# A two-layer perceiver kernel: value products of layer 1 in groups of three steps, batch 1's values projected earlier

## The chip, the core and the metric

The kernel runs on one core of a Trainium2 chip. The metric is the device time in microseconds (us) of one execution. Engines: TensorE (PE; its weight loads are listed as PEld), VectorE (DVE), ScalarE (ACT), GpSimd (POOL) and SyncE (SP), which here only starts transfers.

## What is computed

Two layers, each a cross attention from 4 x 128 queries to a context of 4 x 2048 rows, a self attention over the 128 queries, and a mixture of experts; 16 heads of width 8, float32. Layer 1's cross attention has a mask. Cut to what matters here, with `layernorm` ahead of each block and biases left out:

```python
q = split_heads(x @ Wq);  k = split_heads(ctx @ Wk);  v = split_heads(ctx @ Wv)
scores = einsum('bhqd,bhkd->bhqk', q, k) / sqrt(8)
scores = where(mask == 0, very_negative, scores)          # layer 1 only
x = x + merge_heads(einsum('bhqk,bhkd->bhqd', softmax(scores), v)) @ Wo
x = x + self_attention(x)
x = x + experts(x)                                        # 8 routed, top 2, and shared ones
```

## The kernel before

A cross attention of one batch is done in two halves of 8 heads, and each half in 16 steps (`kt`) of 128 context rows. `n` counts batches through both layers: 0 to 3 in layer 0, 4 to 7 in layer 1. There are 128 steps a layer. A step is:

- `score` (L1082, L1086), in two banks of 4 heads: keys times queries into one of two score tiles `pS` (128 x 1024). In layer 1 a product with the mask's bias comes first in each bank (L1082).
- `exp` (L1395) on ScalarE: the exponential of the score tile into a probability buffer, 128 x 1024 floats.
- `pv` (L1097, helper `values`): 16 float32 matmuls a step that multiply probabilities with values into the sums `pO`. Each makes 9 output rows and stands at one of four 32-row positions; the trace counts two records for a matmul, so a step is x16 and two steps are x32.

The score of a step waits until the exponential of two steps ago has emptied its tile; the exponential waits until the value products that read its probability buffer last are done. `home` gives the buffer: four of them a layer, `p_sb` and in layer 0 `mbf`, in layer 1 the first 2048 columns of `ctx_sb` (batch 0's context, by then used).

Each half needs a shift, the maximum of its scores, before its first score. It is found a half ahead: `max` (L1030) multiplies 512 keys of one head into one of three tiles (`pT`, `pX`), VectorE takes the maximum (L1684; in layer 1 L1686, with the mask), 32 of these a half; then `xmax` (L1706), a turn on TensorE (`xshift`, L1052) and the shift rows on VectorE (L1713). In the order lists, `N` stands for the next of these in a fixed sequence.

The three tiles also serve, in the order of their claims, every projection (`key`, `val`, L991 and L1018), the stacks of queries and keys (`xstack`, `stq`, `stk`, L1060, tiles of 32 output rows, copied by ScalarE or VectorE) and the small products of the self attention. `val` projects a quarter of a batch's values (8 records on TensorE), and ScalarE copies it into `v_sb` (L1377), which has room for two batches.

Between the layers (`MIDDLE`) stand layer 0's experts: `up0` (L1213), a gelu on ScalarE (L1482), `down0` (L1229), a weighing on VectorE (L1842), first for batches 0 and 1, then for 2 and 3. Within the second group stand the keys of batch 1 of layer 1 and layer 1's first maxima. The first group's hidden values use the half of `v_sb` that batch 1's values need; POOL's `fill ones` puts its column of ones back (L2009).

The order is written out by hand. `PLAN` is opening, steps of layer 0, middle, steps of layer 1, ending; `steps` lists scores and value products, and `AFTER` says what follows which of them. Every engine walks the same `PLAN` and does its part in that order, so the order of items is the order of each queue. In `steps`, after each odd step of a half, the value products of the steps three and two back follow.

Of the kernel before, what the change touches and what calls it, by code (L numbers as in the profile page):

```python
# [22 lines left out]
B, T, D, H, S2 = 4, 128, 128, 16, 2048  # L23
# [96 lines left out]
def max_steps():  # L120
# [95 lines left out]
    ('score', 1, 0, 3, 0): [N],  # L216
    ('score', 1, 0, 3, 1): [N],
# [37 lines left out]
    ('score', 1, 1, 6, 1): [N],  # L255
    ('score', 1, 1, 7, 0): [N],
# [16 lines left out]
    ('score', 1, 1, 15, 1): [N],  # L273
    ('pv', 1, 1, 13): [('val', 2, 3)],
# [4 lines left out]
    ('pv', 1, 1, 15): [('split', 3, 0), ('key', 3, 1), ('split', 3, 1)],  # L279
    ('score', 2, 0, 2, 0): [('take', 1)],  # L280
    ('score', 2, 0, 2, 1): [N, N],
# [58 lines left out]
    ('score', 2, 1, 14, 1): [('val', 3, 2), N, ('val', 3, 3), N],  # L340
    ('score', 2, 1, 15, 0): [N],
# [9 lines left out]
    ('score', 3, 0, 3, 1): [('xturn', 2), ('stk', 0, 2), N],  # L351
    ('pv', 3, 0, 0): [('stk', 0, 3)],
# [5 lines left out]
    ('pv', 3, 0, 3): [('stk', 0, 5)],  # L358
# [25 lines left out]
    ('score', 3, 1, 6, 1): [('apv', 0, 1), ('swapk', 1)],  # L384
    ('score', 3, 1, 7, 1): [('val', 4, 3)],
# [26 lines left out]
    ('score', 4, 0, 7, 1): [N],  # L412
    ('pv', 4, 0, 5): [('turn', ('x', 2))],
# [12 lines left out]
    ('score', 4, 0, 13, 1): [N],  # L426
    ('pv', 4, 0, 11): [('xstack', 2, 3)],
# [13 lines left out]
    ('score', 4, 1, 3, 1): [N],  # L441
# [1727 lines left out]
```

## Time and profile before

| | |
|---|---|
| median of three runs | 788.79 us (788.47 to 793.91) |
| the profiled execution, its own time | 790.6 us |
| its span, first to last instruction | 788.8 us |
| TensorE busy | 739.8 us, 94% of the span |
| VectorE busy | 590.3 us, 75% |
| ScalarE busy | 448.1 us, 57% |
| mean granted TensorE clock | 0.978 of 2.4 GHz |

In the profile, layer 0's steps run from about 49 to 296 us, the middle to 416 us, layer 1's steps to about 695 us, and the ending to the end. Busy time is not time on the path: matmuls are pipelined, so a matmul's own 0.38 us covers a good part of the next one, and the distance from start to start is what one costs in a full queue. "issue" as a releaser means that the engine waited for nothing that the profile shows.

### The profile page before, as it was taken

Reading aid. Unit: us, or ns where it says so; the run is one execution under the profiler, and the core shown is the slowest. Engines: PE = TensorE matmul, PEld = TensorE weight load, DVE = VectorE, ACT = ScalarE, POOL = GpSimd, SP = SyncE. Lnnn points to the kernel's source line nnn. Section 1 sums busy time; section 2 is a strip of 40 time slices with the busy share of each in tenths; the row PEclk is TensorE's granted clock in tenths of the full one; section 3 lists DMA queues with packets and bytes.
Section 4 is the critical chain, followed back from the end, with each engine's and each line's share of the span. In section 5 each row is a group of like instructions: output and inputs, shape, how many; then the busy total and the mean of one; then the engine's idle time right before and its main releaser. Section 6 shows DMA issues by size and latency. Waiting matters only on the chain.

```text
span 788.8 us, 20465 instructions
## 1 busy us (share of the span) xinstructions
PE 739.8 (94%) x8219; PEld 479.0 (61%) x8219; DVE 590.3 (75%) x1475; ACT 448.1 (57%) x633; POOL 106.1 (13%) x116
## 2 busy tenths in 40 slices
PE   7989999999999999986989999999999999988888
PEld 3235665755576866664764566556656666755566
DVE  7988888888989555545688976887799777466655
ACT  4337676675675775655534555655655656745332
POOL 3611011021100013206003000300121000110000
PEclk9989999999999999998998999999999999999979
DMA  7643504504551000361006400262055210000000
GB/s 264 137 85 56 94 16 69 95 2 81 83 213 42 2 11 3 63 124 48 1 10 102 105 2 2 52 122 45 1 104 86 96 45 2 2 1 1 2 7 8
DMA packets 17088, 45.05 MB, mean 57 GB/s; under 512 B 6923, under 2 KB 7819, under 8 KB 16139
## 3 DMA queue, kind: packets, MB, share of 16 engines
q1 hardware_dynamic: 14979, 35.59, 22.8%
q0 software_dynamic: 1152, 4.19, 1.8%
q10 hardware_dynamic: 864, 3.96, 1.3%
q8 instruction: 66, 1.08, 0.6%
q14 instruction: 27, 0.22, 0.1%
HBM read 18.30 MB, written 0.26 MB: 24 GB/s over the span
## 4 chain that ended last, share of the span: by engine, by line
PE 74%; DVE 15%; issue 4%; ACT 2%; DMA 2%; POOL 1%; SPq 1%; DVEq 0%; ACTq 0%; POOLq 0%
PE pO L1097 13%; PE pS L1086 12%; PE pT L1030 7%; PE pS L1082 7%; PE pX L1030 4%; PE pT L1229 3%; PE pS L1213 3%; DVE mx L1684 3%; PE pT L1018 3%; DVE mx L1699 2%; PE pT L991 2%; PE pS L1246 2%; PE pT L1060 2%; PE pS L991 1%; PE pX L991 1%
## 5 line engine op out<-in xcount | busy, mean ns | idle before, releaser
L1395 ACT ACTIVATE p_sb<-pS 128x1024 f32<-128x1024 f32 x136 | 137.3, 1024 | 99.3 <-PE pS L1086 97.4
L1086 PE MATMUL pS<-qst,big 128*128 128x256 bf16 x1024 | 191.3, 274 | 0.1
L1086 PEld LDWEIGHTS pS<-qst,big 128*128 128x128 bf16 x1024 | 96.3, 98 | 87.7 <-issue 19.9
L1686 DVE CUSTOM_DVE_ANT_0 pT<-pT,mbf 128x512 f32<-128x512 f32 x167 | 115.1, 706 | 26.2 <-PE pT L1030 24.5
L1030 PE MATMUL pT<-big,qst 96*128 96x512 bf16 x320 | 123.4, 388 | 4.5 <-DVE qst L1713 1.4
L1684 DVE TENSOR_REDUCE mx<-pT 128x1 f32<-128x512 f32 x153 | 100.6, 684 | 14.5 <-PE pT L1030 13.4
L1082 PE MATMUL pS<-identb,mbf 128*128 128x512 bf16 x256 | 98.7, 386 | 0.1
L1395 ACT ACTIVATE ctx_sb<-pS 128x1024 f32<-128x1024 f32 x64 | 65.4, 1025 | 45.1 <-PE pS L1086 45.0
L1395 ACT ACTIVATE mbf<-pS 128x1024 f32<-128x1024 f32 x64 | 64.0, 1024 | 27.3 <-PE pS L1086 27.0
L1686 DVE CUSTOM_DVE_ANT_0 pX<-pX,mbf 128x512 f32<-128x512 f32 x89 | 62.9, 707 | 17.6 <-PE pX L1030 16.9
L1097 PE MATMUL pO<-p_sb,v_sb 128*9 128x128 f32 x2048 | 69.4, 273 | 0.0
L1030 PE MATMUL pX<-big,qst 96*128 96x512 bf16 x160 | 62.2, 389 | 2.2 <-DVE mx L1684 0.7
L1097 PEld LDWEIGHTS pO<-p_sb,v_sb 128*9 128x9 f32 x2048 | 50.0, 90 | 17.4 <-issue 15.5
L1684 DVE TENSOR_REDUCE mx<-pX 128x1 f32<-128x512 f32 x71 | 48.5, 684 | 5.6 <-PE pX L1030 4.6
L1970 POOL TENSOR_TENSOR kf<-kf,kp 128x512 f32<-128x512 f32 x14 | 16.5, 1182 | 237.3 <-ACT kf L1368 237.1
L1213 PE MATMUL pS<-xnt,big 128*128 128x256 f32 x144 | 41.1, 392 | 2.2 <-ACT p_sb L1395 1.4
L1030 PEld LDWEIGHTS pT<-big,qst 96*128 96x128 bf16 x320 | 31.2, 98 | 19.0 <-DVE mx L1684 4.0
L1493 ACT ACTIVATE ctx_sb<-pS 88x256 f32<-88x256 f32 x40 | 15.1, 381 | 40.9 <-PE pS L1246 36.7
L1686 DVE DVE_READ_ACCUMULATOR2_ANT mx<- 128x1 f32 x256 | 35.9, 140 | 0.2
L1082 PEld LDWEIGHTS pS<-identb,mbf 128*128 128x128 bf16 x256 | 25.3, 99 | 16.3 <-issue 12.9
L1097 PE MATMUL pO<-mbf,v_sb 128*9 128x128 f32 x1024 | 35.1, 273 | 0.0
L1097 PE MATMUL pO<-ctx_sb,v_sb 128*9 128x128 f32 x1024 | 34.9, 273 | 0.0
(279 smaller groups left out, 1207.2 us busy)
## 6 DMA issues: line engine op xcount, KB each, us to landing
big<-kp SPq DMA_DIRECT2D x384, 64.0 KB, 2.4
mraw<-in_mask POOLq DMA_DIRECT2D x8, 512.0 KB, 5.3
ctx_sb<-in_ctxt ACTq DMA_DIRECT2D x3, 1024.0 KB, 7.0
big<-in_w1t SPq DMA_DIRECT2D x1, 2304.0 KB
big<-in_w2t SPq DMA_DIRECT2D x1, 2304.0 KB
big<-in_wgu SPq DMA_DIRECT2D x1, 1760.0 KB
ctx_sb<-in_ctxt SPq DMA_DIRECT2D x4, 256.0 KB, 5.9
big<-in_wd SPq DMA_DIRECT2D x1, 880.0 KB
```

Source lines behind the costliest of these rows:

```text
L991: mm_(tile[:, cols], w, rhs, start=True, stop=True).then_inc(ready, 1)
L1018: ins = mm_(tile[:, i * 128:(i + 1) * 128], ctx_sb[:, a:a + 128], wx("wv"), start=True, stop=True)
L1030: mm_(tile[:, :], qst[0:SHIFT, b, p, h % 2, :], kst[kst_no(n, half)][0:SHIFT, pair, kc * 512:(kc + 1) * 512], start=True, stop=True).then_ ...
L1082: mm_(o, mb[:, n % 2, k], identb[:, None, :].to_broadcast([128, 4, 128]), start=True, stop=False, skip_group_check=True)
L1086: ins = mm_(o[:, i * 256:(i + 1) * 256], kst[kst_no(n, half)][:, p, k], qst[:, b, half * PU + p, :, :], start=(layer == 0), stop=True, ski ...
L1097: ins = mm_(out[32 * j:32 * j + VW, (g0 + g) * 128:(g0 + g + 1) * 128], vt[:, 4 * (g0 + g) + j, :], p[:, i, (4 * g + j) * 128:(4 * g + j + ...
L1213: mm_(tile[:, 0:256], w1_sb[:, ORDER0[i], k * 128:(k + 1) * 128], xnt[:, columns(FG[0][g])], start=True, stop=True)\
L1229: ins = mm_(tile[:, j * 128:(j + 1) * 128], hid0[g][i % 2][:, k, j * T:(j + 1) * T], w2_sb[:, ORDER0[i] * C0 + k, :], start=(j == 0 and k ...
L1395: nc.scalar.activation(p[:, i, :], tile[:, :], ACT.Exp).then_inc(free, 1)
L1684: v.tensor_reduce(mx[:, h, kc:kc + 1], tile[:, :], AX.X, ALU.max).then_inc(free, 1)
L1686: v.tensor_tensor_reduce(tile[:, :], tile[:, :], mb[:, n % 2, kc * 512:(kc + 1) * 512], 1.0, -3e38, ALU.add, ALU.max, mx[:, h, kc:kc + 1]) ...
L1970: order.step(g.tensor_tensor(f, f, kp[:, 0, ks], ALU.subtract))
```

## The change

All `PLAN` items stay; none is added or dropped.

- `steps`: in layer 0 the value products follow two steps at a time, as before; in layer 1 three at a time, counted through both halves of a batch (ten groups of three and one of two). A group follows the score that is two steps behind its last step.
- `home`, `more_p`, `prob`: layer 1 has six probability buffers: `p_sb` and the first 4096 columns of `ctx_sb`. The second 2048 are batch 1's context.
- `MIDDLE`: the four `val 5` (batch 1 of layer 1) stand among the second group's experts, ahead of layer 1's first probabilities; before, they stood in steps of batches 4 and 5. ScalarE waits for `fill ones` before their first copy. `exp table` follows the last maxima.
- `AFTER`, `OPENING`, `ENDING`: many items stand at other places; `stk 4,0` (with its copy) follows the last value product.

```diff
@@ AFTER
-    ('score', 4, 1, 10, 1): [N, ('val', 5, 0)],
+    ('score', 4, 1, 10, 1): [N],
...
-    ('score', 4, 1, 12, 1): [('val', 5, 1), N, N],
+    ('pv', 4, 1, 9): [N, N],
...
-    ('score', 5, 0, 0, 1): [N, ('val', 5, 3), ('key', 6, 0)],
+    ('score', 5, 0, 0, 1): [N, ('key', 6, 0)],
...
-    ('score', 6, 1, 9, 0): [N, ('stq', 3, 2)],
-    ('score', 6, 1, 9, 1): [N],
-    ('pv', 6, 1, 7): [('stq', 3, 3)],
+    ('pv', 6, 1, 5): [N, ('stq', 3, 2)],
+    ('pv', 6, 1, 7): [('stq', 3, 3), ('stq', 3, 4)],
...
-    ('score', 7, 1, 15, 1): [('stk', 4, 0)],
-    ('pv', 7, 1, 14): [('take', 7), ('fill', 'ka3', 1)],
@@ OPENING
-    ('val', 0, 0), ('val', 0, 1), ('val', 0, 2), ('val', 0, 3), ('warm', 6), ('xstack', 0, 0), ('xstack', 0, 1), ('xstack', 0, 2), ('xstack', 0, 3),
+    ('val', 0, 0), ('val', 0, 1), ('val', 0, 2), ('val', 0, 3), ('warm', 1), ('warm', 6), ('xstack', 0, 0), ('xstack', 0, 1), ('xstack', 0, 2),
...
@@ MIDDLE
+    ('xstack', 1, 5), N, ('up0', 1, 4, 0), ('up0', 1, 4, 1), N, ('down0', 1, 3, 2), ('down0', 1, 3, 3), ('val', 5, 0), N, ('up0', 1, 4, 2), N,
+    ('up0', 1, 4, 3), ('xstack', 1, 6), ('up0', 1, 5, 0), ('up0', 1, 5, 1), N, ('down0', 1, 4, 2), N, ('down0', 1, 4, 3), ('up0', 1, 5, 2),
+    ('up0', 1, 5, 3), N, ('xstack', 1, 7), ('up0', 1, 6, 0), N, ('up0', 1, 6, 1), N, ('down0', 1, 5, 2), ('down0', 1, 5, 3), ('up0', 1, 6, 2), N,
+    ('val', 5, 1), ('up0', 1, 6, 3), ('val', 5, 2), ('up0', 1, 7, 0), N, N, ('up0', 1, 7, 1), ('down0', 1, 6, 2), N, ('down0', 1, 6, 3),
+    ('val', 5, 3), ('up0', 1, 7, 2), N, ('up0', 1, 7, 3), N, N, N, ('up0', 1, 8, 0), ('fill', 'kst', 1), ('up0', 1, 8, 1), N, ('down0', 1, 7, 2), N,
+    ('down0', 1, 7, 3), N, ('up0', 1, 8, 2), ('up0', 1, 8, 3), N, N, ('down0', 1, 8, 2), N, ('down0', 1, 8, 3), N, N, N, N, N, N, N, ('exp table',),
@@ ENDING
-    ('xturn', 7), ('up1', 0, 0, 0), ('up1', 0, 0, 1), ('xback', 7), ('xout', 7), ('stats', ('a', 5)), ('amax', 1, 2, 0), ('up1', 0, 1, 0),
+    ('stk', 4, 0), ('take', 7), ('fill', 'ka3', 1), ('xturn', 7), ('up1', 0, 0, 0), ('up1', 0, 0, 1), ('xback', 7), ('xout', 7), ('stats', ('a', 5)),
@@ steps
-    for u in range(2 * B):
-        for kt in range(KT):
-            out += [("score", layer * B + u // 2, u % 2, kt, bank) for bank in range(2)]
-            if kt % 2:
-                done = [divmod(u * KT + kt - back, KT) for back in (3, 2)]
-                out += [("pv", layer * B + v // 2, v % 2, k) for v, k in done if v >= 0]
-    out += [("pv", layer * B + LAST, 1, kt) for kt in (KT - 2, KT - 1)]
+    every = [(layer * B + b, half, kt) for b in range(B) for half in range(2) for kt in range(KT)]
+    groups = [every[i + 2 * KT * b:min(i + 2 + layer, 2 * KT) + 2 * KT * b] for b in range(B) for i in range(0, 2 * KT, 2 + layer)]
+    for i, (n, half, kt) in enumerate(every):
+        out += [("score", n, half, kt, bank) for bank in range(2)]
+        while groups and every.index(groups[0][-1]) == i - 2:
+            out += [("pv", *step) for step in groups.pop(0)]
+    out += [("pv", *step) for group in groups for step in group]
@@ home
-    _, n, _, kt = key
-    return ("p_sb", ("mbf", "ctx")[n // B])[kt % 4 // 2], kt % 2
+    layer, n = divmod(key[1], B)
+    step = ((2 * n + key[2]) * KT + key[3]) % (6 if layer else 4)
+    return (("p_sb", "mbf"), ("p_sb", "ctx0", "ctx1"))[layer][step // 2], step % 2
@@ program
-        more_p = [t.rearrange("p (i t) -> p i t", i=2) for t in (mbf[:, :], ctx_sb[:, 0:S2])]
+        more_p = [t.rearrange("p (i t) -> p i t", i=2) for t in (mbf[:, :], ctx_sb[:, 0:S2], ctx_sb[:, S2:2 * S2])]
@@ ScalarE, val
                     if n >= 2:
                         act.wait_ge(*weighed(("x", n - 2, 1, KT - 1)))
+                    if n == B + 1:
+                        act.wait_ge(filled, FILLED["fill", "ones", 0] + 1)
```

## Rows read from the trace of the kernel before

**Rows 1.** The page: busy us (share of the span) xinstructions, whole execution.
```profile
PE 739.8 (94%) x8219; PEld 479.0 (61%) x8219; DVE 590.3 (75%) x1475; ACT 448.1 (57%) x633; POOL 106.1 (13%) x116
```

**Rows 2.** The page: the chain that ended last, by engine and by line.
```profile
PE 74%; DVE 15%; issue 4%; ACT 2%; DMA 2%; POOL 1%; SPq 1%; DVEq 0%; ACTq 0%; POOLq 0%
PE pO L1097 13%; PE pS L1086 12%; PE pT L1030 7%; PE pS L1082 7%; PE pX L1030 4%; PE pT L1229 3%; PE pS L1213 3%; DVE mx L1684 3%; PE pT L1018 3%; DVE mx L1699 2%; PE pT L991 2%; PE pS L1246 2%; PE pT L1060 2%; PE pS L991 1%; PE pX L991 1%
```

**Rows 3.** Stretches of 10 us in layer 1: busy us (x instructions), PEclk, DMA share, GB/s.
```profile
436.00:446.00 10.00, 10.00 (x118) 5.55 (x116) 9.86 (x31) 5.73 (x7) 0.53 (x1) 1.00 0.70 157
...
536.00:546.00 10.00, 10.00 (x121) 6.86 (x118) 6.21 (x18) 4.69 (x5) 0.00 (x0) 1.00 0.29 49
```

**Rows 4.** TensorE's waits, 425 to 700 us: us in total, times, longest us.
```profile
PE pX L1143 <- DVE on L1769: 1.1, 1, 1.1
PE pT L1129 <- ACT o_sb L1403: 0.8, 1, 0.8
```

**Rows 5.** TensorE in order of time, 560 to 600 us: start us, us, what.
```profile
572.04 0.38 PE L1082 MATMUL pS<-identb,mbf 128*128 128x512 bf16 x1
572.26 0.38 PE L1086 MATMUL pS<-qst,big 128*128 128x256 bf16 x2
572.47 0.38 PE L1030 MATMUL pX<-big,qst 96*128 96x512 bf16 x1
572.78 1.06 PE L1097 MATMUL pO<-p_sb,v_sb 128*9 128x128 f32 x32
573.78 0.39 PE L1082 MATMUL pS<-identb,mbf 128*128 128x512 bf16 x1
...
580.43 0.62 PE L1097 MATMUL pO<-p_sb,v_sb 128*9 128x128 f32 x16
580.99 0.39 PE L1030 MATMUL pT<-big,qst 96*128 96x512 bf16 x1
```

**Rows 6.** TensorE in order of time, 437 to 455 us.
```profile
440.47 0.40 PE L1060 MATMUL pT<-qp,pick 128*32 128x256 bf16 x4
440.80 0.39 PE L1030 MATMUL pX<-big,qst 96*128 96x512 bf16 x1
...
441.77 1.06 PE L1097 MATMUL pO<-p_sb,v_sb 128*9 128x128 f32 x32
442.65 0.39 PE L1060 MATMUL pT<-qp,pick 128*32 128x256 bf16 x4
442.98 0.39 PE L1082 MATMUL pS<-identb,mbf 128*128 128x512 bf16 x1
```

**Rows 7.** TensorE in order of time, 470 to 486 us.
```profile
472.76 1.05 PE L1018 MATMUL pT<-ws_x,ctx_sb 128*128 128x128 f32 x8
473.65 0.38 PE L1082 MATMUL pS<-identb,mbf 128*128 128x512 bf16 x1
```

**Rows 8.** Stretches between the layers and at layer 1's start, columns as in rows 3.
```profile
396.00:402.00 6.00, 6.00 (x43) 5.04 (x43) 4.07 (x13) 2.07 (x5) 0.00 (x0) 1.00 0.01 3
402.00:414.00 12.00, 9.69 (x59) 7.05 (x57) 10.65 (x34) 4.29 (x8) 0.00 (x0) 1.00 0.07 12
414.00:424.00 10.00, 8.62 (x30) 3.67 (x31) 7.72 (x21) 2.05 (x2) 6.92 (x1) 0.66 0.63 104
```

**Rows 9.** All engines in order of time, 395 to 425 us.
```profile
412.69 0.73 DVE L1686 CUSTOM_DVE_ANT_0 pX<-pX,mbf 128x512 f32<-128x512 f32 x1
...
414.57 1.23 DVE L1713 TENSOR_TENSOR qst<-pT,cst 32x1024 bf16<-32x1024 bf16 x1 [0.40 <-PE pT L1052]
...
416.08 0.38 PE L1082 MATMUL pS<-identb,mbf 128*128 128x512 bf16 x1
```

**Rows 10.** ScalarE in order of time, 687 to 697 us.
```profile
688.34 1.94 ACT L1395 ACTIVATE p_sb<-pS 128x1024 f32<-128x1024 f32 x2 [0.25 <-PE pS L1086]
...
694.23 0.25 ACT L1444 CAST mbf<-pT 96x128 bf16<-96x128 f32 x1
695.32 0.59 ACT L1403 COPY o_sb<-pO 128x512 f32<-128x512 f32 x1 [0.84 <-PE pO L1097]
```

**Rows 11.** Line 1377, ScalarE's copies of projected values: duration ns min/median/max.
```profile
L1377 ACT COPY v_sb<-pT x22: 579/587/592, 97.9 to 628.0; 128x512 f32<-128x512 f32 x22
```

**Rows 12.** Line 2009, POOL's refill of the ones: duration ns, first and last start.
```profile
L2009 POOL MEMSET v_sb<- x1: 558/558/558, 362.4 to 362.4; 128x256 f32 x1
```

More of the change, by code:

```diff
@@ L272 @@
     ('score', 1, 1, 15, 0): [N, N],
-    ('score', 1, 1, 15, 1): [N],
-    ('pv', 1, 1, 13): [('val', 2, 3)],
+    ('pv', 1, 1, 13): [N, ('val', 2, 3)],
     ('score', 2, 0, 0, 0): [N],
@@ L278 @@
     ('score', 2, 0, 1, 1): [N],
-    ('pv', 1, 1, 15): [('split', 3, 0), ('key', 3, 1), ('split', 3, 1)],
-    ('score', 2, 0, 2, 0): [('take', 1)],
-    ('score', 2, 0, 2, 1): [N, N],
+    ('pv', 1, 1, 15): [('split', 3, 0), ('take', 1), ('key', 3, 1)],
+    ('score', 2, 0, 2, 1): [('split', 3, 1), N, N],
     ('score', 2, 0, 3, 0): [N],
@@ L339 @@
     ('score', 2, 1, 14, 0): [N],
[L340 to L341 removed]
+    ('score', 2, 1, 14, 1): [('val', 3, 2), N, ('val', 3, 3), N, N],
     ('score', 2, 1, 15, 1): [N],
@@ L411 @@
     ('score', 4, 0, 7, 0): [N],
-    ('score', 4, 0, 7, 1): [N],
-    ('pv', 4, 0, 5): [('turn', ('x', 2))],
+    ('pv', 4, 0, 5): [N, ('turn', ('x', 2))],
     ('score', 4, 0, 8, 0): [N],
@@ L425 @@
     ('score', 4, 0, 13, 0): [N],
-    ('score', 4, 0, 13, 1): [N],
-    ('pv', 4, 0, 11): [('xstack', 2, 3)],
+    ('pv', 4, 0, 11): [N, ('xstack', 2, 3)],
     ('score', 4, 0, 14, 0): [N],
@@ L482 @@
     ('score', 5, 0, 7, 0): [('xback', 4), N],
-    ('score', 5, 0, 7, 1): [('mask', 2, 0), N],
-    ('pv', 5, 0, 5): [('mload', 5)],
+    ('pv', 5, 0, 5): [('mask', 2, 0), N, ('mload', 5)],
     ('score', 5, 0, 8, 0): [N],
@@ L531 @@
     ('score', 5, 1, 15, 0): [N, N],
-    ('score', 5, 1, 15, 1): [N],
-    ('pv', 5, 1, 13): [('val', 6, 2), ('val', 6, 3)],
+    ('pv', 5, 1, 13): [N, ('val', 6, 2), ('val', 6, 3)],
     ('score', 6, 0, 0, 0): [N],
@@ L536 @@
     ('score', 6, 0, 1, 0): [N],
-    ('score', 6, 0, 1, 1): [('take', 5), N],
+    ('pv', 5, 1, 15): [('take', 5), N],
     ('score', 6, 0, 2, 0): [N, ('split', 7, 0), ('key', 7, 1)],
@@ L604 @@
     ('score', 6, 1, 15, 0): [N],
-    ('score', 6, 1, 15, 1): [N],
-    ('pv', 6, 1, 13): [('val', 7, 2), ('val', 7, 3)],
+    ('pv', 6, 1, 13): [N],
     ('score', 7, 0, 0, 0): [('fill', 'ka', 1), N],
@@ L609 @@
     ('score', 7, 0, 1, 0): [N],
-    ('score', 7, 0, 1, 1): [N],
-    ('pv', 6, 1, 14): [('stk', 3, 0)],
-    ('pv', 6, 1, 15): [('take', 6)],
+    ('pv', 6, 1, 15): [N, ('stk', 3, 0), ('take', 6)],
     ('score', 7, 0, 2, 0): [N],
@@ L650 @@
     ('score', 7, 1, 8, 1): [('aturn', 1, 1)],
-    ('score', 7, 1, 9, 1): [('stq', 4, 0)],
-    ('pv', 7, 1, 6): [('stq', 4, 1)],
+    ('pv', 7, 1, 7): [('stq', 4, 0), ('stq', 4, 1)],
     ('score', 7, 1, 10, 0): [('aback', 1, 1)],
@@ L698 @@
+    ('apply', ('x', 1)), ('turn', ('x', 1)), ('key', 5, 0), ('xq', 1), ('key', 5, 1), ('split', 5, 0), ('route', 0, 1), ('xstack', 1, 0),
+    ('key', 5, 2), ('fill', 'ones', 0), ('mask', 0, 1), ('xstack', 1, 1), ('split', 5, 1), ('gt', 1), ('key', 5, 3), ('down0', 1, 0, 2),
+    ('xstack', 1, 2), ('xstack', 1, 3), ('mload', 2), ('down0', 1, 0, 3), ('up0', 1, 1, 2), ('up0', 1, 1, 3), N, N, ('up0', 1, 2, 0),
     ('split', 5, 2), ('split', 5, 3), ('up0', 1, 2, 1), N, ('down0', 1, 1, 2), ('down0', 1, 1, 3), ('up0', 1, 2, 2), ('up0', 1, 2, 3), N,
```

222 lines of the change are left out of this document (90 added, 132 removed), and 15 rows, old and new, of tables (ENDING, MIDDLE).

## The prediction

> **What bounds the kernel now.** I read the busy times first: TensorE is busy for 94% of the span, VectorE for 75%, ScalarE for 57% [rows 1]. Then the chain of waits: three quarters of the chain that ended last are TensorE's, first its value products (L1097), score products (L1086, L1082) and maximum chunks (L1030) [rows 2]. Neither view says what a change in one stage is worth, so I cut layer 1 into stretches of 10 us: there TensorE is busy for 10.00 of 10, while VectorE goes from 9.86 early in the layer to 6.21 later [rows 3]. From 425 to 700 us, nearly all of layer 1, TensorE's waits for another engine are four, 2.4 us in all; the two longest are shown [rows 4]. So layer 1 is one queue of TensorE work, and what is taken out of this queue is gained nearly whole, except in its first 30 us, where VectorE is full too. Last I read TensorE's instructions in order of time, to price a step by the distance from its start to the next start.
>
> **Part 1, the grouping.** It removes no matmul: 128 steps of 16 value products in layer 1 stay. What can fall is the price of turning from scores to value products and back. In [rows 5] a start follows a start after 0.21 us (572.26 to 572.47), but the value products begin 0.31 us after the matmul ahead of them: 0.10 to go in. Two steps take 1.00 us to the next start, one step 0.56: a step costs 0.44, and 0.12 is paid once per run, to come out. A run of value products costs 0.21 us beside its work.
>
> How many runs go? Counting both orders as the code writes them out (score steps, the grouping, and the entries of `AFTER`), runs of value products with no other TensorE step inside fall in layer 1 from 70 to 47: not to 44, since some maxima, stacks and projections stand inside a group. By that count the gain is 23 x 0.21 = 4.8 us. But before the change many runs stand next to a stack (`xstack`, `stq`, `stk`; 128x32 tiles), and there the exit isn't paid: in [rows 6] the two steps from 441.77 take 0.88 = 2 x 0.44, and the stack behind them takes the same 0.33 us as a stack that stands alone (440.47). What costs is the turn from full-width to narrow output tiles, whichever product makes it. The Trainium skill, in TensorEngine Tiling (Array Packing), section Key Properties, speaks against the count of runs too: changing the tiling mode, and not just the tile, drains TensorE. By this rule layer 1 would gain 8 x 0.21 = 1.7 us and not 4.8; the trace agrees, with 0.88 against 1.00 us.
>
> I count entries into narrow tiles (value products, stacks, turned maxima): layer 1 goes from 80 to 72, because stacks that stood beside the pairs now stand alone. Layer 0 goes from 82 to 83, the stretch between the layers from 23 to 24, opening and ending stay at 6 and 8. Net -6 x 0.21 = **-1.3 us**. Bounds: -0.3, if the drains that go lie in layer 1's first 30 us or where VectorE is as late; -4.8, if each run pays.
>
> The two more buffers remove a wait that isn't there: ScalarE's exponentials wait for scores, and TensorE's list of waits has no probability in it [rows 4]. Nothing; bound on the gain 0.3.
>
> **Part 2, batch 1's values.** Each of the four projections (`val 5`) takes 0.89 us of TensorE's time in layer 1 (472.76 to 473.65 in [rows 7]), with no idle around it: **-3.6 us** there. It is paid again where they go. Between 396 and 402 us TensorE is busy for 6.00 of 6 among the experts, and then from 402 to 414 VectorE is, 10.65 of 12, which works off the maxima whose last one releases the shift of layer 1's first scores [rows 8]. `val 5,0` goes in at about 393 us, the others at about 398 to 402: behind them every maximum chunk comes later by 0.89 to 3.56 us. VectorE has only 12 - 10.65 = 1.35 us of idle to make it up, and some of that is the short chain of maximum, negation and shift (0.73 and 1.23 us in [rows 9]) ahead of the first score at 416.08. Taken back 0.4: **+3.2 us**. Bounds: 3.6, nothing hidden; 0, all under VectorE's tail. I stay near the upper end, since the row in which they stand has a full TensorE.
>
> Four ScalarE copies of 0.59 us move with them [rows 11], into a stretch in which ScalarE is busy for 2.07 of 6 us [rows 8]. Behind a copy that is late stand the gelus, and behind those the next expert's second product; with ScalarE two thirds idle this costs nothing, without that cover 0.59 each. ScalarE's new wait for the refilled ones is over long before: POOL's memset starts at 362.4 and takes 0.56 us [rows 12]. No DMA moves; SP's key loads are released by the last expert's product and start as much later as that ends; they are for the half-batch after the one that starts then. POOL's mask load only changes places with a stack's product.
>
> **Part 3, the ends of layer 1.** `stk 4,0` now stands behind the last value product. On ScalarE its copy (0.25 us) and its stack come ahead of the copy of the sums at 695.32 [rows 10]; what waits for that is the last batch's output. About 0.25 + 0.2 for the stack, less what VectorE's router would have held up anyway: **+0.3 us**; bounds 0 and 0.7.
>
> Three scores in a row press on two score tiles. Half a step's scores take 0.43 us (572.04 to 572.47 in [rows 5]), a step 0.86, and exponentials follow each other after 0.92 (two in 1.94) [rows 10]. With two maximum chunks of 0.21 a step takes 1.28 us: no wait. In the last half of batch 3 no maxima are left, and the group of steps 4 to 6 stands behind two `attend` products that also need exponentials. There the third score waits for the first's exponential: that is done after 0.86 + 0.16 (a matmul's 0.38 less its 0.22) + 1.02 = 2.04 us, and the third score could start after 1.72. That is 0.3 us, and a little for the two `attend` ahead: **+0.4 us**, bounds 0 and 1.6 (four such groups).
>
> The rest (layer 0's maxima in other places, the opening's warm-up products, the exponential table behind the maxima) is the same steps in another order: 0, within 1 us either way, one VectorE maximum of 0.73 and a start of TensorE [rows 9].
>
> Sum: -1.3 - 3.6 + 3.2 + 0.3 + 0.4 = -1.0. Against the profiled execution's own 790.6 us (a span of 788.8) that is 789.6; that execution lies 1.8 above the median of the runs, 788.79. Predicted: 788.79 - 1.0 = **787.8 us**.
>
> **Rivals.** *Each run pays* (the change's own promise): 23 x 0.21 - 1.3 = 3.5 us more come back, 784.3. Against it stands 441.77 to 442.65.
>
> *The values are free, and the clock holds.* If the four projections vanish under VectorE's tail, 3.2 us more come back: 784.6. From 414 to 424 the granted clock is 0.66, a stretch at 1.2 GHz and the rest at 2.4, after TensorE idled 2.3 of 12 us [rows 8]. That costs 10 x 0.34 = 3.4 us, and where TensorE has more work ahead of layer 1 it may not fall. Both: 781.2. For it: VectorE, not TensorE, ends that stretch. Against it: the tail behind the last expert product, in which TensorE idles, has the same steps as before.
>
> *The other side: three scores against two tiles.* If the third score of each group waits 0.3 us for the first's exponential, 43 groups cost 12.9 instead of 0.4, and the time is about 800. It decides from 30 groups on (9 us). In its favour: 0.86 is less than 0.92. Against it: outside the last half-batch the two chunks a step keep TensorE at 1.28. The Trainium skill warns of this in TensorEngine Tiling (Array Packing), PSUM Bottleneck: tiling speeds up TensorE, not the emptying of PSUM. The trace before has no such wait in layer 1.
>
> **Chances.** Forecast, 784.8 to 792: 0.68. Each run pays: 0.10. Values free, with or without the clock: 0.13, of it 0.06 below 781. Three scores wait: 0.09, of it 0.06 above 797. One per cent, 7.9 us, is about what a measurement here tells from no change, as the three runs before span 5.4 us. So faster 0.07, same 0.87, slower 0.06. The range takes in the bounds of the terms and the nearer parts of the rivals: 782 to 794; outside it lie about 0.07 on the lower and 0.07 on the upper side.
>
> **What would show it.** Right: runs of three steps take 3 x 0.44 + 0.12 = 1.44 us to the next start; lone stacks still 0.33; the first layer 1 score starts 3.2 + 2 x 0.21 = 3.6 us later than 416.08, and the copy of the last sums 695.32 + 3.6 - 3.6 - 1.7 + 0.7 = 694.3. Wrong: a first score at 416 (values free), TensorE waits on ScalarE's probabilities or exponentials in many groups (slower), or a pair with a stack behind it that pays 0.12.

## The result and the profile after

The changed kernel takes 797.93 us (median of 13 runs, 796.14 to 801.71) beside 789.81 for the kernel before in the same runs (13, 788.47 to 797.38): ratio 1.0092, 95% interval 1.0072 to 1.0112. It is slower by 8 us; the forecast was 787.8, and the range ended at 794. The profiled execution took 796.86 us with a span of 795.0 (before: 790.6 and 788.8).

Of the kernel after, the page's busy times, which answer to [rows 1]:

```profile
PE 741.5 (93%) x8219; PEld 480.0 (60%) x8219; DVE 589.1 (74%) x1475; ACT 447.1 (56%) x633; POOL 106.3 (13%) x116
```

The instructions are as many as before on every engine. TensorE's busy time rises by 1.7 us of the span's 6.2; in the rest TensorE does nothing. The copy of the last sums, forecast for 694.3, starts at 700.77. The list of TensorE's waits from 425 to 700 us (us in total, times, longest us) shows for whom it waits; before there were four, 2.4 us in all [rows 4]. In the changed kernel, lines up to this part of the code have moved up by some 43: L987 is a maximum chunk (L1030 before), L1039 and L1043 a score (L1082, L1086), L1054 a value product (L1097), L1645 VectorE's maximum (L1686), L1672 its shift (L1713).

```profile
PE pS L1039 <- DVEq L1685: 1.6, 2, 1.0
PE pT L931 <- DVE qst L1672: 0.9, 1, 0.9
PE pX L987 <- DVE mx L1645: 0.7, 2, 0.6
PE pT L1017 <- DVE mx L1645: 0.7, 1, 0.7
PE pT L987 <- DVE mx L1645: 0.6, 3, 0.3
PE pT L1086 <- DVE mx L1645: 0.4, 1, 0.4
PE pT L1086 <- ACT kf L1325: 0.4, 1, 0.4
PE pT L1009 <- DVE mx L1645: 0.3, 1, 0.3
PE pX L1121 <- DVE mx L1645: 0.3, 1, 0.3
PE pS L1039 <- ACT ctx_sb L1354: 0.2, 1, 0.2
PE pX L987 <- DVE qst L1672: 0.2, 1, 0.2
PE pT L1100 <- DVE on L1728: 0.2, 1, 0.2
```

Twelve lines, 6.5 us, and ten of them wait for VectorE: for its maxima (mx), for the shift (qst; DVEq L1685 is the signal that VectorE gives behind it), or for a copy (on). Exponentials, which I had watched, appear once, with 0.2 us (ctx_sb).

The same in stretches of 10 us, columns as in [rows 3]; in the first two TensorE had 10.00 and 10.00 before:

```profile
436.00:446.00 10.00, 9.72 (x102) 5.37 (x100) 9.86 (x31) 5.88 (x8) 0.53 (x1) 1.00 0.72 151
536.00:546.00 10.00, 10.00 (x112) 6.90 (x114) 7.43 (x23) 6.10 (x8) 0.00 (x0) 1.00 0.29 49
...
586.00:596.00 10.00, 8.21 (x86) 4.62 (x85) 8.09 (x23) 3.44 (x4) 0.00 (x0) 1.00 0.56 93
```

In the first, where VectorE is near full, TensorE now has a gap; in the second, where VectorE has slack, it has none. But VectorE's share of a stretch doesn't tell where the gaps are: the largest is in the third, with VectorE at 8.09 of 10, and from 426 to 436 us TensorE is full (10.00) with VectorE at 9.83. The stretches between the layers, columns as there; they answer to [rows 8]:

```profile
402.00:414.00 12.00, 11.77 (x80) 9.60 (x80) 9.75 (x29) 5.38 (x11) 0.00 (x0) 1.00 0.00 0
414.00:424.00 10.00, 6.85 (x29) 2.75 (x28) 8.40 (x25) 1.68 (x2) 5.16 (x1) 0.83 0.55 90
```

TensorE is fuller ahead of layer 1 (11.77 of 12, before 9.69), emptier behind (6.85 of 10, before 8.62), and the clock from 414 to 424 is 0.83 where it was 0.66.

How VectorE falls behind is seen at the middle of batch 2 (layer 1's third), where the second half's shift is written. TensorE and then VectorE of the changed kernel (start us, us, what, the idle time ahead and its releaser):

```profile
584.50 1.06 PE L1054 MATMUL pO<-ctx_sb,v_sb 128*9 128x128 f32 x32
585.49 0.39 PE L987 MATMUL pT<-big,qst 96*128 96x512 bf16 x1
...
586.59 0.38 PE L1043 MATMUL pS<-qst,big 128*128 128x256 bf16 x2
587.52 0.39 PE L987 MATMUL pX<-big,qst 96*128 96x512 bf16 x1 [0.55 <-DVE mx L1645]
588.16 0.23 PE L1009 MATMUL pT<-identb,mneg 128*32 128x128 bf16 x1 [0.26 <-DVE mx L1645]
...
590.72 0.44 PE L931 MATMUL pT<-cst,xn 128*128 128x128 f32 x2 [0.86 <-DVE qst L1672]
```

```profile
585.12 0.60 DVE L1526 TENSOR_SCALAR xn<-x_sb,mv,rstd 128x128 f32<-128x128 f32 x2
...
586.70 0.70 DVE L1645 CUSTOM_DVE_ANT_0 pX<-pX,mbf 128x512 f32<-128x512 f32 x1
587.32 0.73 DVE L1645 CUSTOM_DVE_ANT_0 pT<-pT,mbf 128x512 f32<-128x512 f32 x1
587.97 0.73 DVE L1645 CUSTOM_DVE_ANT_0 pT<-pT,mbf 128x512 f32<-128x512 f32 x1
588.62 0.73 DVE L1645 CUSTOM_DVE_ANT_0 pX<-pX,mbf 128x512 f32<-128x512 f32 x1
...
589.44 1.23 DVE L1672 TENSOR_TENSOR qst<-pT,cst 32x1024 bf16<-32x1024 bf16 x1
```

VectorE's maxima follow each other after 0.65 us (587.32 to 587.97 to 588.62). A step has two: 1.30 us. TensorE needs 1.28 for a step of scores with two chunks, as the forecast had it. So while scores run VectorE gains nothing on TensorE. What else it has to do, here 1.58 us between 585.12 and 586.70 for a normalisation and the negated maxima, it can make up only while TensorE is at value products. The group ended at 585.49, no other came before 592, and TensorE waited three times. The kernel with the values moved but pairs kept has the same work there:

```profile
584.88 0.38 PE L1030 MATMUL pX<-big,qst 96*128 96x512 bf16 x1
585.19 1.06 PE L1097 MATMUL pO<-p_sb,v_sb 128*9 128x128 f32 x32
586.18 0.44 PE L974 MATMUL pT<-cst,xn 128*128 128x128 f32 x2
```

```profile
582.11 0.70 DVE L1688 CUSTOM_DVE_ANT_0 pX<-pX,mbf 128x512 f32<-128x512 f32 x1
...
584.84 1.23 DVE L1715 TENSOR_TENSOR qst<-pT,cst 32x1024 bf16<-32x1024 bf16 x1
```

From the first of these maxima to the shift it is 2.73 and 2.74 us (582.11 to 584.84, 586.70 to 589.44). But a pair stands under the shift, from 585.19 to 586.18, and the turn behind it waits for nothing.

### The profile page after: what moved, and what is told of

It is laid out like the page before. It is cut to its first block, busy times and chain, and to the rows that moved or that the text cites. A ratio compares the mean times of both kernels' runs of the same rounds, so it can differ in the third digit from the quotient of the medians.

```text
span 795.0 us, 20464 instructions
## 1 busy us (share of the span) xinstructions
PE 741.5 (93%) x8219; PEld 480.0 (60%) x8219; DVE 589.1 (74%) x1475; ACT 447.1 (56%) x633; POOL 106.3 (13%) x116
## 4 chain that ended last, share of the span: by engine, by line
PE 71%; DVE 21%; issue 3%; ACT 2%; DMA 1%; SPq 0%; DVEq 0%; POOL 0%; ACTq 0%; POOLq 0%
PE pO L1054 14%; PE pS L1043 11%; PE pT L987 8%; PE pS L1039 5%; PE pX L987 4%; PE pS L1170 3%; PE pT L1186 3%; DVE pT L1645 3%; DVE mx L1643 3%; DVE mx L1658 2%; PE pT L975 2%; PE pT L948 2%; PE pS L1203 2%; DVE qst L1672 2%; DVE pX L1645 2%
## 5 line engine op out<-in xcount | busy, mean ns | idle before, releaser
L1043 PE MATMUL pS<-qst,big 128*128 128x256 bf16 x1024 | 190.1, 274 | 0.1
L1354 ACT ACTIVATE p_sb<-pS 128x1024 f32<-128x1024 f32 x116 | 116.8, 1022 | 80.9 <-PE pS L1043 79.4
L1043 PEld LDWEIGHTS pS<-qst,big 128*128 128x128 bf16 x1024 | 96.2, 98 | 89.0 <-issue 18.0
L1645 DVE CUSTOM_DVE_ANT_0 pT<-pT,mbf 128x512 f32<-128x512 f32 x172 | 118.6, 707 | 32.9 <-PE pT L987 31.5
L987 PE MATMUL pT<-big,qst 96*128 96x512 bf16 x323 | 123.8, 388 | 4.6 <-ACT kf L1325 1.0
L1354 ACT ACTIVATE ctx_sb<-pS 128x1024 f32<-128x1024 f32 x84 | 85.9, 1024 | 66.4 <-PE pS L1043 66.2
L1039 PE MATMUL pS<-identb,mbf 128*128 128x512 bf16 x256 | 98.0, 383 | 1.9 <-DVEq L1685 1.6
L1645 DVE CUSTOM_DVE_ANT_0 pX<-pX,mbf 128x512 f32<-128x512 f32 x84 | 59.4, 707 | 20.5 <-PE pX L987 19.8
L987 PE MATMUL pX<-big,qst 96*128 96x512 bf16 x157 | 61.3, 390 | 2.4 <-DVE mx L1643 0.7
L1054 PE MATMUL pO<-p_sb,v_sb 128*9 128x128 f32 x1728 | 59.8, 275 | 0.0
L1054 PEld LDWEIGHTS pO<-p_sb,v_sb 128*9 128x9 f32 x1728 | 42.8, 91 | 11.9 <-issue 10.1
L987 PEld LDWEIGHTS pT<-big,qst 96*128 96x128 bf16 x323 | 31.4, 97 | 26.8 <-issue 7.6
L1054 PE MATMUL pO<-ctx_sb,v_sb 128*9 128x128 f32 x1344 | 44.7, 273 | 0.0
L1054 PEld LDWEIGHTS pO<-ctx_sb,v_sb 128*9 128x9 f32 x1344 | 33.8, 91 | 6.6 <-issue 5.9
L1645 DVE DVE_READ_ACCUMULATOR2_ANT mx<- 128x1 f32 x256 | 35.9, 140 | 0.2
L1054 PE MATMUL pO<-mbf,v_sb 128*9 128x128 f32 x1024 | 35.3, 273 | 0.0
```

The lines of the kernel that those rows point to most:

```text
L987: mm_(tile[:, :], qst[0:SHIFT, b, p, h % 2, :], kst[kst_no(n, half)][0:SHIFT, pair, kc * 512:(kc + 1) * 512], start=True, stop=True).then_ ...
L1039: mm_(o, mb[:, n % 2, k], identb[:, None, :].to_broadcast([128, 4, 128]), start=True, stop=False, skip_group_check=True)
L1043: ins = mm_(o[:, i * 256:(i + 1) * 256], kst[kst_no(n, half)][:, p, k], qst[:, b, half * PU + p, :, :], start=(layer == 0), stop=True, ski ...
L1054: ins = mm_(out[32 * j:32 * j + VW, (g0 + g) * 128:(g0 + g + 1) * 128], vt[:, 4 * (g0 + g) + j, :], p[:, i, (4 * g + j) * 128:(4 * g + j + ...
L1354: nc.scalar.activation(p[:, i, :], tile[:, :], ACT.Exp).then_inc(free, 1)
L1645: v.tensor_tensor_reduce(tile[:, :], tile[:, :], mb[:, n % 2, kc * 512:(kc + 1) * 512], 1.0, -3e38, ALU.add, ALU.max, mx[:, h, kc:kc + 1]) ...
```

## The experiments

Each ratio is against runs of the kernel before on the same chip (medians of 789.8 to 790.6 us). Times scatter by up to 9 us between runs of one kernel, with the mean granted clock of the span (the last section), and in the profiled executions the clock is 0.99 to 1.00 from 424 to 700 us. So beside the time I give layer 1's own length in the profiled execution: from the start of its first shift (414.57 before, 417.43 after) to the start of the copy of the last sums (695.32 and 700.77). Two things disturb it: from 414 to 424 us the clock is 0.66 in the kernel before and e15, 1.00 in e8, e9 and e12 and 0.83 to 0.89 in the others; and e9's stretch holds a fall to 0.83 from 510 to 520 us, where the others have 1.00.

| kernel | time us | ratio to before, 95% interval | first shift to last copy |
|---|---|---|---|
| before | 789.81 | 1 | 280.75 |
| after | 797.93 | 1.0092 (1.0072 to 1.0112) | 283.34 |
| e1 values only | 792.09 | 1.0015 (0.9994 to 1.0036) | 275.16 |
| e2 cover back | 796.33 | 1.0069 (1.0044 to 1.0094) | 280.91 |
| e3 cover taken | 794.66 | 1.0063 (1.0038 to 1.0088) | 282.26 |
| e4 all covers | 797.11 | 1.0080 (1.0050 to 1.0110) | 280.85 |
| e6 groups aligned | 799.19 | 1.0113 (1.0084 to 1.0142) | 283.13 |
| e10 after, aligned | 797.49 | 1.0094 (1.0077 to 1.0111) | 283.35 |
| e11 anchored | 792.99 | 1.0031 (1.0012 to 1.0051) | 278.36 |
| e8 values in the wait | 787.17 | 0.9959 (0.9944 to 0.9974) | 274.79 |
| e9 aligned, in the wait | 795.54 | 1.0073 (1.0055 to 1.0092) | 284.25 |
| e12 anchored, in the wait | 789.21 | 0.9988 (0.9972 to 1.0004) | 277.81 |
| e13 before, short maxima | 787.74 | 0.9970 (0.9950 to 0.9990) | 277.80 |
| e14 after, short maxima | 791.16 | 1.0016 (0.9998 to 1.0035) | 277.33 |
| e16 pairs, short maxima | 788.51 | 0.9969 (0.9947 to 0.9991) | 274.20 |
| e15 anchored, short maxima | 788.07 | 0.9969 (0.9953 to 0.9985) | 275.43 |

The stretch before holds the four values (4 x 0.89), those of all other kernels but e3 and e13 do not; so the grouping and what came with it are to be compared with e1: 283.34 - 275.16 = 8.2 us longer, where 1.7 less was forecast.

The theories: A, TensorE lost a cover at the middle of a batch, where the pair of steps 12 and 13 stood between the shift and the second half's first score, and a group of three now comes behind that score. B, the maxima of three steps in a row outrun VectorE. C, the loss comes with the moved values. Later D, the loss is in the items beside the groups (turns, keys, stacks, maxima that stand in other places than before), and V, which is B with its reason: VectorE's chunk takes as long as half a step of TensorE.

**e1, the values alone.** The kernel before with the changed `MIDDLE`, no `val 5` in `AFTER`, and ScalarE's wait for the refilled ones; pairs and four buffers. The other three entries go in the same way.

```
-    ('score', 4, 1, 10, 1): [N, ('val', 5, 0)],
+    ('score', 4, 1, 10, 1): [N],
```

> The kernel before with the new order between the layers (batch 1's values among the experts) and nothing else: pairs and four buffers stay. Theory A (a missing cover at the turn from a batch's first half to its second makes the loss) and theory B (six maxima in three steps outrun VectorE) both say: layer 1 gives up 4 x 0.89 = 3.6 us, the stretch between the layers grows by about 2.9 (first shift of layer 1 at 417.43 instead of 414.57 us in the profiles after and before), so -0.7 us: 788 to 790. Theory C (the moved values make the loss): at least 3 us slower, 793 or more.

The first shift came at 416.80, the last copy at 691.96. The time is that of the kernel before within its interval; the median, 792.09, lies above the 788 to 790 of A and B and below the 793 of C, with half of the runs at a mean clock of 0.972. The stretch decides: it is shorter than before. C falls: the loss is in layer 1's order, not in the values.

**e2, the cover put back into the change.**

```
-        while groups and every.index(groups[0][-1]) == i - 2:
+        while groups and every.index(groups[0][-1]) == i - (1 if layer and half == 0 and kt == KT - 1 else 2):
```

> The changed kernel, but the group of steps 12 to 14 of a first half stands ahead of the second half's first score again, as TensorE's work while VectorE writes the shift. Theory A: the waits at the four turns (about 1.2, 0.8, 2.0 and 1.2 us in the profile after, against 0.4, 0, 0.2 and 0.3 before) fall by 3 to 4 us in all: 794 to 795. Theory B: VectorE is late with the maxima all the same, within 1 us of the changed kernel's 797.9. Theory C: no change, 797.9.

Both waits for DVEq L1685, 1.6 us, are gone from the list, and the stretch is 2.4 us shorter (283.34 to 280.91). The mx lines stay. So A is true and a part, not the whole: the fall is less than the 3 to 4 us that it had forecast.

**e3, the cover taken from the kernel before.**

```
+                if layer and u % 2 == 0 and kt == KT - 1:
+                    held = pair
+                else:
+                    out += pair
+            elif layer and u % 2 and kt == 0:
+                out += held
```

> The kernel before, with one thing of the change: in layer 1 the pair of steps 12 and 13 of a first half stands behind the second half's first score; pairs and four buffers stay. Theory A: TensorE waits for the shift at four turns, 0.6 to 1.2 us each: 792 to 794, and the waits stand at the scores' mask product. Theory B: pairs don't outrun VectorE, 789 to 790. Theory C: 789 to 790.

Waits for the shift's signal appear in TensorE's list,

```profile
PE pS L1086 <- DVEq L1730: 1.2, 2, 0.6
PE pT L978 <- DVE qst L1717: 0.9, 1, 0.9
```

and the stretch is 1.5 us longer (280.75 to 282.26). A's price is larger, since the two executions differ ahead of the first moved pair already: from the first shift to the second it is 35.07 us before, with the clock at 0.66 from 414 to 424 us, and 33.71 in e3, with 0.83. From the second shift to the last copy, where the clock is 1.00 in both, it is 245.68 and 248.55. I take these 2.9 us as A's price. The time went up by 3 to 7 us by its interval; of the profiled execution's 3.6 us of span 0.8 lie ahead of layer 1 and 1.3 behind it.

**e4, e2 with two more covers**: `xturn` behind the first group's steps again, `stk 4,0` ahead of the last value products.

```
-    ('score', 5, 0, 3, 1): [N, ('split', 6, 1), ('xturn', 4)],
-    ('pv', 5, 0, 2): [N, ('key', 6, 2)],
+    ('score', 5, 0, 3, 1): [N, ('split', 6, 1)],
+    ('pv', 5, 0, 2): [('xturn', 4), N, ('key', 6, 2)],
```

> As the run with the cover back, and two more covers restored: the turn of the last batch's sums stands behind the group of value products and not ahead of it (waits of about 0.5 us each in the profile after), and the stack of the ending stands ahead of the last value products again. Theory A: 1 to 2 us less than with the cover at the turns alone, 792 to 793.5. Theory B: within 1 us of 797.9. Theory C: as B.

A miss: 280.85 is e2's stretch again. Two waits of 0.4 us at the turns of sums (L1086) are gone; in their place the maximum chunks wait 0.9 us for mx and no longer 0.6, and a score 0.3 us for an exponential. A TensorE that no longer waits at one place waits at the next one.

**e6, groups of 3, 3, 3, 3, 2, 2 per half in the order before** (with the values moved and six buffers).

```
+    cuts = (0, 3, 6, 9, 12, 14) if layer else range(0, KT, 2)
+    groups = [every[KT * u + a:KT * u + b] for u in range(2 * B) for a, b in zip(cuts, [*cuts[1:], KT])]
```

> The order of the kernel before, with batch 1's values among layer 0's experts, six probability buffers, and layer 1's value products in groups of 3, 3, 3, 3, 2, 2 per half: every half ends with the same two pairs as before, so nothing is moved away from the shift, and every other step stands where it stood. Narrow entries in layer 1 fall from 80 to 69. From the first shift of layer 1 to the copy of the last sums the same order with pairs took 275.2 us (416.80 to 691.96), the change with its cover put back 280.9. Theory D (grouping costs nothing; what the change set beside the groups, the turns, keys and maxima that now stand several in a row ahead of a group, costs the rest): 272 to 275.5 us, time 788 to 792. Theory B (six maximum chunks and six scores between two groups outrun VectorE and ScalarE, wherever the rest stands): 279 to 282 us, time 795 to 798.

283.1: as long as the change, without its order. But the text above is wrong in one point: items that the plan hangs on a value product moved with it. The longest waits of TensorE in this kernel:

```profile
PE pX L1032 <- DVE mx L1690: 2.8, 1, 2.8
...
PE pX L1032 <- DMA big<-kp: 1.4, 1, 1.4
```

The 2.8 us come from a mask load. POOL issues it in its queue behind the split of a key that hangs on `('pv', 5, 0, 3)` and so came two steps later:

```profile
505.83 1.16 POOL L1974 TENSOR_TENSOR kf<-kf,kp 128x512 f32<-128x512 f32 x1 [8.78 <-ACT kf L1370]
...
509.19 0.57 POOL L2024 DMA_DIRECT2D mraw<-in_mask  x1 [0.30 <-POOL kp L1978]
```

So e6 tells neither B nor D; it showed what an anchor is worth.

**e10, the change with the same cuts** (and `swapq 3` after a score).

> The changed kernel with nothing but its groups cut anew (3, 3, 3, 3, 2, 2 per half, so that a pair again covers each shift), and one rotation (swapq of batch 3) set after the score where its group stood. Theory A alone (only the missing cover costs): 275 to 277 us from the first shift of layer 1 to the copy of the last sums, time 790 to 793. Theory D: the turns, keys and maxima stand as in the change, so 279 to 282 us and 795 to 797 us, and the waits on the maxima (mx) in TensorE's list stay at some 3 us. Theory B: the same as D here; the run with the order before tells B from D.

283.35. A alone falls once more: with a pair under every shift the change is as long as without.

**e11, only the value products move.** All other items keep their order among themselves as in e1; groups of 2, 3, 3, 3, 3, 2.

```
+    cuts = (0, 2, 5, 8, 11, 14)
...
+            due.setdefault(KT * u + b + 1, []).extend(every[KT * u + a:KT * u + b])
```

> Batch 1's values among the experts, six probability buffers, and layer 1's value products in groups of 2, 3, 3, 3, 3, 2 per half. Unlike the run with groups of 3, 3, 3, 3, 2, 2, in which every item that the plan hangs on a value product moved with it (a key's last part two steps later, and with it a mask load behind the key's split on POOL: TensorE waited 2.81 us for it), nothing but the value products moves here: scores, maxima, keys, turns, stacks and loads keep their order among themselves as with pairs. Entries into narrow tiles fall from 80 to 69, runs of value products from 69 to 47. From the first shift of layer 1 to the copy of the last sums, pairs took 275.2 us. Theory B (groups of three leave VectorE or ScalarE behind by themselves): 279 us or more, 795 us or more. Theory D (the loss is in the items that moved with the groups or lost their cover): 275.2 - 11 x 0.21 = 272.9, and 788 to 791 us; up to 275 if a turn or a key that stood behind a pair now waits 0.3 to 0.6 us a few times.

278.36, between the two: 3.2 us longer than pairs, where 2.3 less would be the drains' worth. So D holds for about 5 of the 8.2 us (283.34 to 278.36, A's share in it), and grouping costs the other 3.2 by itself. Its waits, TensorE and then VectorE at one of them:

```profile
510.77 0.39 PE L1055 MATMUL pX<-big,qst 96*128 96x512 bf16 x1 [0.59 <-DVE mx L1713]
511.09 1.06 PE L1122 MATMUL pO<-ctx_sb,v_sb 128*9 128x128 f32 x32
```

```profile
509.35 0.69 DVE L1701 TENSOR_SCALAR mbf<-mraw 128x1024 bf16<-128x1024 int32 x1 [0.35 <-DMA mraw<-in_mask]
509.96 0.69 DVE L1713 CUSTOM_DVE_ANT_0 pX<-pX,mbf 128x512 f32<-128x512 f32 x1
```

VectorE turns a mask into a bias (0.61 to the next start) with the load's wait ahead of it, and TensorE's next chunk finds no tile free until a maximum has been read; the value products follow only behind it. With pairs, one had stood a step earlier.

**e13, e14, e16, e15: VectorE relieved.** In layer 1 its maxima read 256 of a chunk's 512 columns, so half of the keys is left out of them; all else is as in the kernel before, the change, e1 and e11.

```
-                    v.tensor_tensor_reduce(tile[:, :], tile[:, :], mb[:, n % 2, kc * 512:(kc + 1) * 512], 1.0, -3e38,
+                    v.tensor_tensor_reduce(tile[:, 0:256], tile[:, 0:256], mb[:, n % 2, kc * 512:kc * 512 + 256], 1.0, -3e38,
```

> The kernel before, but layer 1's maxima on VectorE read only the first 256 of every chunk's 512 columns (the other half of the keys is left out of the maxima; TensorE computes the chunks whole). Theory V: with whole chunks VectorE takes 0.65 us per chunk from start to start, 1.31 for a step's two, just what TensorE needs for a step's scores and chunks, so VectorE works off everything else it does only while value products run. Here VectorE gets about 0.25 us per chunk back. With pairs that cover was enough but in the first half of layer 1: 785 to 790 us beside 790.

> The changed kernel with the same halved maxima. V: what the change costs is VectorE falling behind between groups that come every 3.9 us instead of 2.6, and TensorE waiting for its chunks and its shift; with VectorE relieved the difference to the kernel before with halved maxima falls from +7 us to between -2 and +2 us. Rival (the loss is in TensorE's own order, in ScalarE's copies or in the key loads, whatever VectorE does): +5 to +8 us remain.

> The run with batch 1's values moved alone (pairs, four buffers), with the same halved maxima: the pair to the next run. 785 to 790 us.

> The run with groups of 2, 3, 3, 3, 3, 2 in which only the value products move, with the same halved maxima. V: the 11 entries fewer now pay, 1.5 to 2.5 us below the pairs with halved maxima, and the stretch from the first shift to the last copy is shorter than theirs (with whole maxima it was 3.2 us longer: 278.4 and 275.2). Rival, groups of three cost by themselves whatever VectorE does: still 1 to 3 us above.

A maximum now takes 0.43 us instead of 0.70. The change stands 3.4 us above the kernel before (791.16 and 787.74), not 8.1; its stretch is 3.1 us longer than that of pairs (277.33 and 274.20), not 8.2; and of its waits for mx in layer 1 one is left:

```profile
PE pS L1039 <- DVEq L1685: 1.2, 2, 0.8
...
PE pT L1017 <- DVE mx L1645: 0.4, 1, 0.4
```

So 5 of the 8.2 us are VectorE's pace in its maxima; the shift's two waits, A, stay. V's bound for the change (2 us) is missed by 1.4. A's price, 2.4 us in e2, would account for that, but the cover was not put back with short maxima. The order of e11 comes out level with pairs in time (788.07 and 788.51) and 1.2 us longer in its stretch, where whole maxima gave 3.2. The sign doesn't turn, so V missed here: it had e15 1.5 to 2.5 us below the pairs. The rival, that groups of three cost by themselves, fits the stretch and not the time. The drains that go, 11 entries of 0.21, don't show. From 425 to 700 us TensorE's list has 1.1 us of waits that it doesn't have with pairs; what took the rest is not shown.

**e8, the values in TensorE's wait.** e1 with three of the four projections moved from among the experts to the wait around layer 1's first shift: two ahead of the turned maxima (L1052) and one behind them. There e1 waits 1.84 and 0.79 us:

```profile
416.55 0.22 PE L1052 MATMUL pT<-identb,mneg 128*32 128x128 bf16 x1 [1.84 <-DVE mneg L1695]
...
418.08 0.39 PE L1030 MATMUL pT<-big,qst 96*128 96x512 bf16 x1 [0.79 <-DVE qst L1715]
```

```
-    ('down0', 1, 8, 3), N, N, N, N, N, N, N, ('exp table',),
+    ('down0', 1, 8, 3), N, N, ('val', 5, 1), N, ('val', 5, 2), N, ('val', 5, 3), N, N, N, ('exp table',),
```

> The run with batch 1's values moved alone (pairs, four buffers) with three of its four value projections set where TensorE waits between the experts and layer 1: two ahead of the turned maxima (a wait of 1.84 us there) and one ahead of the chunks behind the shift (0.79 us). If those waits hold a projection of 0.89 us each: the first shift of layer 1 starts at 414.8 to 415.6 instead of 416.80, and the whole is 1 to 2.5 us below 792.1. If the projections take a tile, or ScalarE's copy of 0.59 us comes ahead of something, and so hold up VectorE's last maxima: 416.5 or later, and nothing is gained.

It beats both kernels, 787.17 us, 0.41% below before. TensorE in e8 at the same place:

```profile
414.20 1.06 PE L1018 MATMUL pT<-ws_x,ctx_sb 128*128 128x128 f32 x8
415.09 1.06 PE L1018 MATMUL pX<-ws_x,ctx_sb 128*128 128x128 f32 x8
416.20 0.22 PE L1052 MATMUL pT<-identb,mneg 128*32 128x128 bf16 x1
416.35 1.16 PE L1018 MATMUL pT<-ws_x,ctx_sb 128*128 128x128 f32 x8
```

and the stretch around it, columns as in [rows 3], first e8, then e1:

```profile
412.00:424.00 12.00, 10.97 (x70) 6.62 (x67) 10.67 (x33) 5.71 (x8) 6.14 (x1) 1.00 0.50 82
```

```profile
412.00:424.00 12.00, 8.80 (x43) 4.32 (x42) 10.54 (x31) 2.79 (x4) 5.79 (x1) 0.86 0.49 81
```

The projections fit, and the clock holds at 1.00. Counted from the start of the span the first shift moved by 0.35 us only (416.80 to 416.45) and not to 415.6. But e8's execution was late before its edit begins. Up to POOL's refill of the ones both kernels do the same, and e1 starts it at 362.05, e8 at 364.27:

```profile
362.05 0.56 POOL L2011 MEMSET v_sb<- 128x256 f32 x1
```

```profile
364.27 0.56 POOL L2011 MEMSET v_sb<- 128x256 f32 x1
```

From the refill to the first shift it is 54.75 us in e1 and 52.18 in e8: 2.6 us less, about what three projections of 0.89 us take and more than the 1.2 to 2.0 expected. The clock doesn't make this, as e8 has the lower one from 360 to 380 us (0.83; e1 has 0.87 and then 0.96). So among the experts the projections stood in the path of the first shift, and in the wait they don't. From the refill to the last copy e8 is 2.9 us shorter (329.91 and 326.97).

**e9 and e12, e6 and e11 with the values in the wait.**

> The last two edits together: groups of 3, 3, 3, 3, 2, 2 in the order before, and three value projections in TensorE's wait ahead of layer 1. By D and waits that hold the projections: 275.2 - 2.3 us from the first shift to the last copy, and a first shift at 415.2; 3 to 4 us below the run with the values moved alone, so 786 to 789 beside 789.8 for the kernel before. By B: 795 or more.

> The run before this one in the list, with three of batch 1's value projections in TensorE's wait ahead of layer 1, which alone brought 787.2 us beside 790.35. D: 2.3 us less than that, 784 to 786 us, ratio 0.992 to 0.995. B: 790 or more.

795.54 and 789.21: each below its kernel without that edit (799.19 and 792.99), and above e8 with its pairs. From the refill to the first shift e9 takes 52.11 us where e6 takes 55.42, and e12 53.07 where e11 takes 54.68. In time e9 lies where B had it, e12 3 us above D's range and 0.8 below B's: with whole maxima groups of three cost in every form tried.

## Why the prediction was wrong

*The step that failed: "With two maximum chunks of 0.21 a step takes 1.28 us: no wait."* I set these 1.28 us against ScalarE's exponential, 0.92, and not against VectorE's two maxima. The number was in my rows, 0.73 us for one [rows 9] and 9.86 of 10 busy [rows 3]; from start to start it is 0.65, 1.30 a step. VectorE has no slack while scores run, and its other steps need the value products as their cover. Three steps between groups instead of two leave it late by more than its tiles hold. In the sum this term was 0.4 us; with the grouping's gain in it, layer 1 was to be 1.7 us shorter than with pairs, and it was 8.2 longer, 5.1 of which go with shorter maxima.

The Trainium skill states the form of this in TensorEngine Tiling (Array Packing), section PSUM Bottleneck: tiling makes TensorE faster, not the emptying of PSUM. I had cited it for the rival of the score tiles. The trace agrees with it for another tile: TensorE's six mx lines after the change sum to 3.0 us, and with halved maxima 0.4 us is left (e14). The Trainium skill, in VectorE: DVE Perf Modes, section Why PSUM operands drop a tier, states that an operand of fp32 in PSUM leaves VectorE at its plain rate. No run here tests that, as these maxima read the same kind of operand in all of them; what the traces show is that half of the columns bring the time from 0.70 to 0.43 us.

*The step that was left out: "The rest ... 0, within 1 us either way."* I priced what each moved step costs and not what it had covered. The pair behind a half's last score hid the 1.23 us of the shift. Put back it gives 2.4 us in layer 1 (e2), taken from the kernel before it costs 2.9 (e3). The rest of the rest, keys, turns and maxima in other places, is put at the 2.6 us between e2 and e11 (280.91 and 278.36); their groups are also cut differently, so this is an estimate.

*Part 1, the grouping's gain:* its unit was right: a run of three steps takes 1.43 us to the next start (forecast 1.44).

```profile
644.36 1.50 PE L1054 MATMUL pO<-ctx_sb,v_sb 128*9 128x128 f32 x48
645.79 0.39 PE L987 MATMUL pX<-big,qst 96*128 96x512 bf16 x1
```

Whether the 1.7 us came back is not shown: no grouped order has a shorter stretch than its pairs, e15 included.

*Part 2, the values:* this held. The first shift came 2.9 us later (forecast 3.6 with two entries), inside the bounds; from POOL's refill on, at 362.37 before [rows 12] and 362.75 after, it is 2.5 us (52.20 and 54.68). The projections cause it: with three of them in the wait e8 takes 52.18, as the kernel before. The rest of the middle's new order was not tried alone. In layer 1 e1's stretch is 5.6 us shorter, not 3.6; 1.7 of it lie in the first half (449.64 - 414.57 = 35.07 before, 450.19 - 416.80 = 33.39), at whose start, from 414 to 424 us, the clock was 0.66 before [rows 8] and 0.83 in e1. The other 3.9 lie in the two halves in which the values stood.

*Part 3:* TensorE's turn behind layer 1 waits 0.9 us for the copy of the last sums (0.8 before), a score 0.2 us for an exponential. Both small, as forecast.

*The rivals:* values free falls with the 2.5 us from the refill to the first shift. Each run pays falls with the time, though what the grouping gave by itself is not shown. Three scores against two tiles gave about 800, near the result, by another mechanism: the engine that runs late is VectorE, not ScalarE, and not in each group but where it has something else to do. What I listed as wrong signs ("TensorE waits on ScalarE's probabilities or exponentials in many groups") did not come; waits on the maxima were not on the list.

## What to carry over

Before steps are grouped, compare the two engines' time per step inside the group, not their busy shares: an engine at 75% of the span can have no slack at all in the part that is made longer. For each step that moves, ask what it was hiding, and price that as a wait. And work that can stand anywhere on TensorE belongs into a wait that another engine sets, where it also holds the clock.

## What the hardware did that was not expected

The scatter between runs of one kernel goes with the mean granted clock of the span. Of the kernel before, runs at 0.983 took 788.2 to 789.4 us and the two at 0.972 took 794.8; in the profiled executions the clock is 0.99 to 1.00 from 424 to 700 us, so it is lost elsewhere. Two executions show where: e1's (0.985, 788.41 us) and e16's (0.974, 791.43), which do the same up to layer 1's maxima. From 20 to 30 us the clock is 1.00 in e1 and 0.66 in e16, from 190 to 200 it is 1.00 and 0.83, and e16 starts POOL's refill 3.3 us later (362.05 and 365.31). So a start in layer 1 can't be compared between two executions to better than that; counted from the refill this difference is gone.

e1 had 0.972 in six of twelve runs (793.07 to 794.28 us; 788.41 and 788.60 at 0.985). e8, e9 and e12, which fill TensorE's wait ahead of layer 1, had none under 0.978 in 24 runs. That the filled wait is the cause is argued from the 1.00 in e8's row, not shown: the clock falls in other places too. The gain of e8 over e1 is 4.9 us in the medians. At a like clock it is about 3 us (785.18 beside 788.41 and 788.60 at 0.985), and the traces from the refill to the last copy have 2.9. So some 3 us are work that the wait now hides, and the rest fits e1's six slower runs.
